# Keys and values projected through a PSUM bank of their own, the next tile's keys in four products spread over the slot

## The chip, the cores and the metric

The kernel runs on the 8 cores of one Trainium2 chip, two dies of four cores. Each core works on its own and exchanges nothing with the others. The metric is the device time of the slowest core, in microseconds (us). In what follows PE is TensorE, DVE VectorE, ACT ScalarE, POOL GpSimd and SP SyncE.

## What is computed

The block is a half-step feed-forward layer, a gated delta-rule attention and a second half-step feed-forward layer, each on a layer-normalised input and added to the residual. Nearly all of the time is the attention: 2 sequences of 2048 tokens, width 512, 16 heads with 128 key and 128 value channels, all float32.

```
q = short_conv(x @ Wq.T); k = short_conv(x @ Wk.T); v = short_conv(x @ Wv.T)    # causal, 4 taps, then silu
v_hat = k @ Wsv.T;  e = v_hat - v;  s = [|e|_2, |e|_1, 1 - cos(v_hat, v)]
beta = sigmoid(mlp_b(s));  amp = mlp_a(s)
g = -exp(A_log) * softplus(k / |k| * amp + dt_bias)
qn = q / |q|;  kn = k / |k|
per token:  S = S * exp(g_t);  delta = (v_t - k_t S) * b_t;  S = S + k_t (x) delta;  o_t = q_t S / sqrt(128)
o = o * rsqrt(mean(o*o) + eps) * norm_w * sigmoid(x @ Wg1.T @ Wg2.T + bg2);   out = o @ Wo.T
```

## The kernel before

A core owns one tile of 512 tokens of one sequence and needs outputs for it alone, but the state S comes from all the tokens before. So each core walks all four tiles of its sequence (zeros stand ahead where there are fewer), and the last of them is its "own". The work is cut into slots, one for each head and tile: 16 heads by 4 tiles. `head_body` writes one body of 16 slots (4 heads): it stands once as "first", is looped three times as "next", and a "tail" of 5 slots drains it. In a slot six stages run at once, each one tile further back: `project` (tile j), `mix` (j-1), `scores` (j-2), `inverse` (j-3), `chunks` (j-4), `finish` (j-5). The four engines each have an instruction list written out by hand for a slot, and run it strictly in that order; counting semaphores (`need(engine, signal, count)`) join them. There is no scheduler: what stands first in the list goes first, and an instruction that waits holds everything behind it on its engine.

What each stage does in a slot, with the lines of the profile:

- `project(j, x)` (L770): the 128 channels of q (own tile only), k and v of one head, each as four accumulated products of 128x128 weights with 128x512 inputs, a "slice" each. The output goes to one of two PSUM banks, `wide0` and `wide1`, that all 512-column outputs share in turn: the table `WIDE` gives the order, and `claim` waits until the last user of the bank was read. q, k, v, vT, v_hat, two coefficient spreads, the gate, o turned and k turned all pass through these two.
- `take_raw(j, x)` on ACT (L1075, L1076) reads that bank twice: a plain copy into `raw` and a copy scaled by the last tap. `conv_tap` on DVE (L1359) adds the other three taps, `silu_of` on ACT (L1084) follows. `turn_v` (L828) transposes v, `predict` (L793) makes v_hat. `square_*` on ACT (L1098) and `token_sums` on PE (L806, into a bank `sums` of its own) make the norms; `square_roots` (L1264, L1265) on ACT and `features` (up to L1405) on DVE end the stage. `hidden` and `weigh_hidden` on POOL start the next one from the features.
- `products(j, l)` (L851), l = 0 to 6, are the scores of level l; `pick` and `scale_up` (L1525) on DVE read them and scale the keys for the next level, so levels alternate between PE and DVE.
- `level_x(j, l)` (L868 and others), `take_x` on ACT (L1200), `grow(j, l)` (L896 and others), `take_n` on ACT and `turn_n` on DVE (L1538, L1542) invert the triangular matrix level by level in the banks `inv` and `acc`. `turn_n(j, 0)` (L1538) stands on DVE behind `features(j-1)`.
- `read_state(j, u)` (L936), `right_side` on DVE, `solve` (L948), `take_w` on ACT (L1246), `write_state` (L957) and `new_state` on DVE (L1568) are the recurrence over the four chunks u of 128 tokens.

On ACT a slot begins with `take_q_carry, take_raw(XQ), start_n, take_x(1), take_raw(XK)`. On SP the weights of the next head are loaded once per head (`wqkv`, 768 KB), and a body ends in a barrier.

Four slots make a head. They are named here by what only they have: the **q slot** (q projected, and the recurrence's output read), the **gate slot** (gate, output norm), the **scores slot** (query scores) and the **plain slot** (none of these).

Of the kernel before, what the change touches and what calls it, by code (L numbers as in the profile page):

```python
# [28 lines left out]
P = 128  # L29
# [171 lines left out]
def first_ffn(nc, sh, d, ident, bwT, half_bias, tabs, live, yT, g1T, wg1, x1):  # L201
# [4 lines left out]
    with ExitStack() as ctx:  # L206
# [136 lines left out]
WIDE = (("qc", "project"), ("q", "project"), ("k", "project"), ("v", "project"), ("vT", "project"), ("vhat", "project"),  # L343
        ("bc_a", "mix"), ("bc_c", "mix"), ("gate", "finish"), ("oT", "finish"), ("kT", "inverse"))
# [16 lines left out]
def head_body(nc, sh, d, h, mode, M, PS, Sm):  # L361
# [43 lines left out]
    proj = sig("proj", "project", 3, 2)  # L405
# [85 lines left out]
    def reader(j, name):  # L491

        if name in ("q", "k", "v"):
            return raw, nth((XQ, XK, XV), j, "qkv".index(name))
# [9 lines left out]
    def values(stage, j):  # L504

        return M["vT"][:, tile(stage, j) + NT * (head_of(stage, j) % 2), :]

# [104 lines left out]
    with nc.Block() as block:  # L612
# [139 lines left out]
        def _(pe):  # L752
# [8 lines left out]
            def project(j, x, slices=range(sh.kt)):  # L761
# [6 lines left out]
                out = claim(j, "qkv"[x]) if slices[0] == 0 else wide(j, "qkv"[x])  # L768
# [3 lines left out]
                if slices[-1] == sh.kt - 1:  # L772
                    mm.then_inc(Sm["proj"], 1)

# [21 lines left out]
            def token_sums(j):  # L796
# [3 lines left out]
                need(pe, sums_out, sums_out.upto(j - 1))  # L800
                for n, name in enumerate(SQUARES if own("project", j) else SQUARES[:1]):
# [169 lines left out]
            def out_products(j, piece):  # L971
# [8 lines left out]
                for n in range(piece * 2, piece * 2 + 2):  # L980
                    mm = pe.matmul(PS["sums"][:, 0:sh.width], M["o_all"][:, n, s * P:(s + 1) * P], M["wo"][:, n, :],
# [13 lines left out]

            for j in range(slots):
# [11 lines left out]
                grow(j, 1)  # L1008
                products(j, 2)
                write_state(j, 0)  # L1010
                project(j, XV, range(2, 3))
                level_x(j, 2)
# [4 lines left out]
                products(j, 3)  # L1017
                solve(j, 1)
# [4 lines left out]
                products(j, 4)  # L1023
                read_state(j, 2)
# [5 lines left out]
                grow(j, 4)  # L1030
                solve(j, 2)
                products(j, 5)
                token_sums(j)
                out_products(j, 5)
                write_state(j, 2)
                level_x(j, 5)
                read_state(j, 3)
                grow(j, 5)
                gate_rows(j)
                spread(j, "bc_c", 0, bc_c)  # L1040
                products(j, 6)
                out_products(j, 6)
                solve(j, 3)
                level_x(j, 6)
                turn_o(j)
                write_state(j, 3)
                turn_k(j)
# [3 lines left out]
        def _(act):  # L1051
# [7 lines left out]
            def take_raw(j, x):  # L1059
# [5 lines left out]
                need(act, proj, proj.at(j, nth((XQ, XK, XV), j, x)))  # L1065
# [3 lines left out]
                ps = wide(j, "qkv"[x])  # L1069
# [136 lines left out]
            def start_n(j):  # L1206
# [4 lines left out]
                need(act, t_out, t_out.upto(j - 1))  # L1211
                act.copy(part_n(1), near_block(tile("inverse", j), 0)).then_inc(Sm["n_out"], 1)
# [79 lines left out]
            for j in range(slots):  # L1292
# [12 lines left out]
                take_n(j, 2)  # L1305
                silu_of(j, XK)
# [28 lines left out]
                take_k(j)  # L1335
# [3 lines left out]
        def _(dve):  # L1339
# [273 lines left out]
            def add_out(j):  # L1613
# [4 lines left out]
                dve.tensor_tensor(M["x1"][:, s, :], M["x1"][:, s, :], PS["sums"][:, 0:sh.width], ALU.add).then_inc(Sm["out_added"], 1)  # L1618
# [78 lines left out]
    "proj raw q_carry q_carried carry conv silu vhat evh sq_act sq_pool sums sums_out roots feats hid hid_out mlp summed2 bexp coef amp "  # L1697
# [31 lines left out]
def attention(nc, sh, d, M):  # L1729

    with ExitStack() as ctx:
# [25 lines left out]
        PS = {"wide": [ps("wide0", [P, TT]), ps("wide1", [P, TT])], "sums": ps("sums", [P, TT]),  # L1757
              "prods": ps("prods", [P, TT]), "inv": ps("inv", [P, TT]), "acc": ps("acc", [P, TT]),
              "chain": ps("chain", [P, TT]), "o": ps("o", [P, TT])}
# [210 lines left out]
```

## Time and profile before

| | |
|---|---|
| median of 3 runs | 2718.7 us (2699.56 to 2776.36) |
| the profiled execution | 2716.95 us, span of its slowest core 2714.7 us |
| spans of the 8 cores in it | 2688.9 to 2714.7 us |
| mean granted TensorE clock of the slowest core | 0.750 |
| PE busy | 2321.0 us, 85% of the span |
| weight loads on PE | 1594.1 us, 59% |
| DVE busy | 1725.7 us, 64% |
| ACT busy | 1509.9 us, 56% |
| POOL busy | 991.1 us, 37% |
| DMA | 34.80 MB, mean 13 GB/s |

The granted clock is a share of 2.4 GHz: 1.0 is that, 0.5 is 1.2 GHz. The page's chain of work that ended last covers the last 27 us alone (the second feed-forward layer), so what sets the length of a slot has to be read from the timelines of the engines. A line number can be a helper's with many callers: L770 is every slice of q, k and v.

### The profile page before, as it was taken

How to read it: one execution, taken by the hardware profiler on the slowest of the kernel's cores; microseconds unless marked ns; L12 is line 12 of the kernel's file. 1: busy time of each engine (PE TensorE's matmuls, PEld its weight loads, DVE VectorE, ACT ScalarE, POOL GpSimd, SP SyncE). 2: the span in 40 equal slices, each digit the busy share in tenths (PEclk: the TensorE clock that was granted, in tenths of full speed). 3: DMA queues.
4: the chain of work that ended last, by engine and by line, in shares of the span. 5: the costliest groups of instructions: out<-in, count | busy, mean ns of one | idle time of the engine just before them, and what ended most of it. 6: DMA issues, size and time to landing. Idle time of an engine off the chain costs nothing. (4 is left out here: it accounts for less than half of the span.)

```text
span 2714.7 us, 97358 instructions; the slowest of 8 cores (2688.9 to 2714.7 us)
## 1 busy us (share of the span) xinstructions
PE 2321.0 (85%) x39432; PEld 1594.1 (59%) x39432; DVE 1725.7 (64%) x4996; ACT 1509.9 (56%) x4887; POOL 991.1 (37%) x1671
## 2 busy tenths in 40 slices
PE   4857898998889888998788898988889888988798
PEld 2435666666666666666556665666566565666553
DVE  4746667566675767666676767666576757577543
ACT  2255566565655666565556666565466656575521
POOL 1024443344334433444244433444244334434310
PEclk9977767666777677776888677776676777677799
DMA  3000000000000000000000000000000000000100
GB/s 121 12 1 14 2 15 3 15 3 2 15 2 15 2 16 2 15 2 3 16 2 15 2 15 3 14 4 3 16 2 15 2 15 3 2 15 3 65 3 35
DMA packets 16301, 34.80 MB, mean 13 GB/s; under 512 B 2528, under 2 KB 5472, under 8 KB 15456
## 3 DMA queue, kind: packets, MB, share of 16 engines
q1 hardware_dynamic: 15552, 27.10, 3.3%
q8 instruction: 319, 5.23, 0.8%
q14 instruction: 142, 1.16, 0.2%
q10 hardware_dynamic: 288, 1.31, 0.1%
HBM read 26.05 MB, written 2.36 MB: 10 GB/s over the span
## 5 line engine op out<-in xcount | busy, mean ns | idle before, releaser
L770 PE MATMUL h_ps_wide<-yT,wqkv 128*128 128x512 f32 x1152 | 665.6, 715 | 8.3 <-PEq L84 5.5
L1525 DVE TENSOR_TENSOR h_keys<-h_keys,h_decay_up 128x512 f32<-128x512 f32 x384 | 288.3, 751 | 157.1 <-PE h_ps_prods L851 157.0
L770 PEld LDWEIGHTS h_ps_wide<-yT,wqkv 128*128 128x128 f32 x1152 | 243.9, 231 | 237.1 <-issue 233.3
L851 PE MATMUL h_ps_prods<-h_keys 128*32 128x16 f32 (+1 forms) x11776 | 278.5, 205 | 77.2 <-issue 27.5
L851 PEld LDWEIGHTS h_ps_prods<-h_keys 128*32 128x32 f32 x11776 | 222.2, 126 | 177.8 <-issue 97.1
L1200 ACT COPY h_xl<-h_ps_inv 128x64 f32<-128x64 f32 x256 | 54.8, 214 | 463.1 <-PE h_ps_inv L868 463.0
L697 POOL TENSOR_TENSOR h_del<-h_u,h_del 128x512 f32<-128x512 f32 x64 | 81.3, 1270 | 575.1 <-DVE h_del L1465 575.1
L936 PE MATMUL h_ps_chain<-h_S,h_keys 128*128 128x128 f32 x480 | 143.9, 392 | 117.9 <-DVE h_S L1568 112.8
L660 POOL TENSOR_TENSOR h_sq_kk<-h_keys 128x512 f32<-128x512 f32 x64 | 82.0, 1281 | 342.3 <-ACT h_keys L1084 342.3
L936 PEld LDWEIGHTS h_ps_chain<-h_S,h_keys 128*128 128x128 f32 x480 | 99.7, 246 | 163.8 <-DVE h_S L1568 128.5
L957 PE MATMUL h_ps_chain<-h_w,h_kT 128*128 128x128 f32 x512 | 152.7, 389 | 43.5 <-ACT h_w L1246 42.8
L1075 ACT COPY h_raw<-h_ps_wide 128x512 f32<-128x512 f32 x144 | 84.4, 586 | 164.2 <-PE h_ps_wide L770 159.9
L679 POOL TENSOR_TENSOR h_hid<-h_feat,w 128x256 f32<-128x256 f32 x192 | 133.6, 696 | 103.4 <-DVE h_feat L1405 90.2
L1359 DVE SCALAR_TENSOR_TENSOR h_v<-h_raw,h_convw,h_v 128x512 f32<-128x512 f32 x192 | 155.9, 812 | 12.7 <-ACT h_v L1076 10.4
L688 POOL TENSOR_TENSOR h_hT<-h_hT,w 128x256 f32<-128x256 f32 x64 | 46.4, 726 | 316.4 <-ACT h_hT L1134 316.4
L1359 DVE SCALAR_TENSOR_TENSOR h_keys<-h_raw,h_convw,h_keys 128x512 f32<-128x512 f32 x192 | 143.5, 747 | 21.6 <-ACT h_keys L1076 20.8
L948 PE MATMUL h_ps_chain<-h_rhs,h_N 128*128 128x128 f32 x512 | 144.4, 371 | 2.9 <-DVE h_rhs L1556 2.8
L817 PE MATMUL h_ps_wide<-ident,h_coef 128*128 128x128 f32 x512 | 126.9, 396 | 20.1 <-ACT h_sq_hh L1098 17.6
L868 PEld LDWEIGHTS h_ps_inv<-h_T,h_near_pairs 32*32 32x32 f32 x8192 | 97.0, 116 | 73.8 <-issue 61.6
L957 PEld LDWEIGHTS h_ps_chain<-h_w,h_kT 128*128 128x128 f32 x512 | 96.9, 236 | 65.6 <-ACT h_w L1246 52.0
L1084 ACT ACTIVATE h_v<-h_v 128x512 f32<-128x512 f32 x64 | 40.3, 630 | 166.0 <-DVE h_v L1359 166.0
L1246 ACT COPY h_w<-h_ps_chain 128x128 f32<-128x128 f32 x256 | 67.0, 262 | 114.1 <-PE h_ps_chain L948 113.7
(233 smaller groups left out, 5596.8 us busy)
## 6 DMA issues: line engine op xcount, KB each, us to landing
wqkv<-in_wq SPq DMA_DIRECT2D x17, 256.0 KB, 2.8
wqkv<-in_wk SPq DMA_DIRECT2D x17, 256.0 KB, 3.2
wqkv<-in_wv SPq DMA_DIRECT2D x17, 256.0 KB, 4.5
yT<-in_wo SPq DMA_DIRECT2D x1, 4096.0 KB, 16.7
f_x<-in_x SPq DMA_DIRECT2D x3, 1024.0 KB, 9.2
ffn_w<-in_ffn_w SPq DMA_DIRECT2D x1, 1024.0 KB, 6.1
bwT_kept<-bwT SPq DMA_DIRECT2D x1, 1024.0 KB, 4.0
x<-in_x SPq DMA_DIRECT2D x1, 1024.0 KB, 14.6
```

Of the source, the lines that this page charges most:

```text
L660: pool.tensor_tensor(M["sq"]["kk"][:, :], k, k, ALU.mult).then_inc(Sm["sq_pool"], 1)
L679: pool.tensor_tensor(to, M["feat"][:, i % 2, :, c:c + 1].broadcast_to([P, NU, 2 * HID]), wide_of(c), ALU.mult)\
L770: mm = pe.matmul(out[:, :], M["wqkv"][:, n % 2, x, t * P:(t + 1) * P], M["yT"][:, t, i * TT:(i + 1) * TT], start=(t == 0), stop=(t == sh.k ...
L817: mm = pe.transpose(out[:, u * P:(u + 1) * P], M["coef"][:, col, u:u + 1].to_broadcast([P, P]), M["ident"][:, :])
L851: mm = pe.matmul(out, M["k"][:, i % 4, u * P + rows.start:u * P + rows.stop], right[:, :, u * per + first:u * per + first + n, 1, :], star ...
L868: mm = pe.matmul(flat(out[q, u * 16:u * 16 + 16], l), near_block(i, l)[q, cols], pairs(T[q, cols], l)[:, :, 0, :], start=True, stop=True)
L936: mm = pe.matmul(PS["chain"][:, 0:P], keys("chunks", j)[:, 0, u * P:(u + 1) * P], M["S"][:, u % 2, :], start=True, stop=True)
L948: pe.matmul(PS["chain"][:, P:2 * P], M["N"][:, i % 2, u * P:(u + 1) * P], M["rhs"][:, u % 2, :], start=True, stop=True).then_inc(Sm["wps"], 1)
L957: mm = pe.matmul(PS["chain"][:, 2 * P:3 * P], M["kT"][:, i % 2, u * P:(u + 1) * P], M["w"][:, u * P:(u + 1) * P], start=True, stop=True)
L1075: act.copy(M["raw"][:, x, TAPS - 1:TAPS - 1 + TT], ps[:, :])
L1359: dve.scalar_tensor_tensor(taps(i, x), M["raw"][:, x, t:t + TT], M["convw"][:, x * TAPS + t:x * TAPS + t + 1], taps(i, x), ALU.mult, ALU.a ...
L1525: dve.tensor_tensor(kk, kk, both_decays(dl, l), ALU.mult).then_inc(Sm["scaled"], 1)
```

## The change

- `WIDE` loses k and v; a bank `kv` of its own takes them (L770 of before is split: `project` for q and v, `project_next_keys` for k). To make room, the bank `sums` is given up: the token sums go to 128 columns of `acc`, the inverse's bank, and `out_products` of the tail writes into `kv`.
- The keys of tile j+1 are projected in slot j, one slice at a time at four places of its second half. The first body projects the keys of its first slot ahead of the loop.
- Since k and v share one bank, `project(j, XV)` waits until `take_raw(j, XK)` has read the keys (`raw`), and `project_next_keys` until `take_raw(j, XV)` has read the values.
- v moves to the slot's start (its first two slices stood behind `level_x(1)` and `read_state(0)`), `level_x(1)` ahead of q, `turn_k` from the end to behind `products(3)`; on ACT `take_k` moves to ahead of `silu_of(XK)`. `level_x` 2, 5 and 6, `grow` 1 and 5, `token_sums`, `gate_rows` move by a place or two.
- `token_sums` waits for `n_out` (the inverse's near part read), `start_n` for `sums_out` (the sums read).

```diff
-WIDE = (("qc", "project"), ("q", "project"), ("k", "project"), ("v", "project"), ("vT", "project"), ("vhat", "project"),
-        ("bc_a", "mix"), ("bc_c", "mix"), ("gate", "finish"), ("oT", "finish"), ("kT", "inverse"))
+WIDE = (("qc", "project"), ("q", "project"), ("kT", "inverse"), ("vT", "project"), ("vhat", "project"),
+        ("bc_a", "mix"), ("bc_c", "mix"), ("gate", "finish"), ("oT", "finish"))
...
-                out = claim(j, "qkv"[x]) if slices[0] == 0 else wide(j, "qkv"[x])
+                if x == XV:
+                    need(pe, raw, raw.at(j, nth((XQ, XK, XV), j, XK)))
+                    out = PS["kv"]
+                else:
+                    out = claim(j, "q")
...
+            def project_next_keys(j, t):
+
+                if mode == "tail":
+                    return
+                i, n = (j + 1) % NT, (j + 1) // NT
+                if n > 0:
+                    pe.wait_ge(Sm[f"w_loaded{n % 2}"], 48 * ((n + 1) // 2))
+                need(pe, raw, raw.upto(j))
+                mm = pe.matmul(PS["kv"][:, :], M["wqkv"][:, n % 2, XK, t * P:(t + 1) * P], M["yT"][:, t, i * TT:(i + 1) * TT],
+                               start=(t == 0), stop=(t == sh.kt - 1))
+                if t == sh.kt - 1:
+                    mm.then_inc(Sm["k_proj"], 1)
...
                 products(j, 0)
+                level_x(j, 1)
                 project_q_carry(j)
                 project(j, XQ)
-                project(j, XK)
+                project(j, XV, range(0, 2))
+                read_state(j, 0)
                 out_products(j, 0)
                 products(j, 1)
-                level_x(j, 1)
-                read_state(j, 0)
-                project(j, XV, range(0, 2))
+                grow(j, 1)
                 solve(j, 0)
...
                 need(act, t_out, t_out.upto(j - 1))
+                need(act, sums_out, sums_out.upto(j - 1))
                 act.copy(part_n(1), near_block(tile("inverse", j), 0)).then_inc(Sm["n_out"], 1)
...
                 take_n(j, 2)
+                take_k(j)
                 silu_of(j, XK)
...
+        PS["sums"] = PS["acc"][:, 256:384]
```

On PE, the start of a plain slot in the order before (L770 x4 are the four slices of k, x2 the first two of v):

```order
L851 MATMUL h_ps_prods<-h_keys 32x16 x16
L770 MATMUL h_ps_wide<-yT,wqkv 128x512 x4
L851 MATMUL h_ps_prods<-h_keys 32x16 x16
L868 MATMUL h_ps_inv<-h_T,h_near_pairs 32x16 x16
L936 MATMUL h_ps_chain<-h_S,h_keys 128x128
L770 MATMUL h_ps_wide<-yT,wqkv 128x512 x2
L948 MATMUL h_ps_chain<-h_rhs,h_N 128x128
```

and the same place in the changed kernel (L892 is `level_x`, L779 v, L960 `read_state`, L875 `products`, L920 `grow`):

```order
L875 MATMUL h_ps_prods<-h_keys 32x16 x16
L892 MATMUL h_ps_inv<-h_T,h_near_pairs 32x16 x16
L779 MATMUL h_ps_kv<-yT,wqkv 128x512 x2
L960 MATMUL h_ps_chain<-h_S,h_keys 128x128
L875 MATMUL h_ps_prods<-h_keys 32x16 x16
L920 MATMUL h_ps_acc<-h_near_pairs,h_xl 32x8x2 x16
L972 MATMUL h_ps_chain<-h_rhs,h_N 128x128
```

The four slices of k are gone from between the two levels of scores; `level_x(1)` and two slices of v stand there now.

On PE, the second half of a plain slot in the changed kernel, from the third `read_state` on (L792 is a slice of the next keys, L852 `turn_v`, L815 `predict`, L841 a spread, L972 `solve`, L898 `level_x(5)`):

```order
L792 MATMUL h_ps_kv<-yT,wqkv 128x512
L960 MATMUL h_ps_chain<-h_S,h_keys 128x128
L852 MATMUL h_ps_wide<-ident,h_v 128x128 x4
L815 MATMUL h_ps_wide<-wsv,h_keys 128x128 x4
L892 MATMUL h_ps_inv<-h_T,h_near_pairs 32x16 x16
L841 MATMUL h_ps_wide<-ident,h_coef 128x128 x4
L920 MATMUL h_ps_acc<-h_NC,h_xl 32x16 x16
L792 MATMUL h_ps_kv<-yT,wqkv 128x512
L972 MATMUL h_ps_chain<-h_rhs,h_N 128x128
L875 MATMUL h_ps_prods<-h_keys 32x32 x8
L898 MATMUL h_ps_inv<-h_T,h_mid_pairs 32x32 x8
```

Before, no row of 512 columns stood in this half of a plain slot; now four do (two are shown, the third stands ahead of the fourth `read_state`, the last behind the fourth `solve`), and `turn_k` has left its end.

## Rows read from the trace of the kernel before

**Rows 1.** Table by stretch: length, busy time of each engine, granted clock (PEclk).

```profile
core 2: us, PE busy (x) PEld busy (x) DVE busy (x) ACT busy (x) POOL busy (x), PEclk, DMA share, GB/s
172.00:2620.00 2448.00, 2133.46 (x38537) 1495.56 (x38535) 1603.10 (x4708) 1438.21 (x4703) 971.22 (x1613) 0.73 0.03 10
...
1558.00:1571.00 13.00, 11.51 (x344) 7.06 (x342) 8.69 (x19) 5.96 (x14) 3.29 (x5) 1.00 0.01 3
1572.00:1589.00 17.00, 16.36 (x208) 13.57 (x212) 10.10 (x36) 14.14 (x54) 8.01 (x13) 0.50 0.01 2
```

**Rows 2.** Timeline of PE: one run of k after a loop boundary, then a plain slot.

```profile
1330.43 6.40 PE L770 MATMUL h_ps_wide<-yT,wqkv 128*128 128x512 f32 x8
...
1554.07 5.52 PE L770 MATMUL h_ps_wide<-yT,wqkv 128*128 128x512 f32 x8
1559.52 0.44 PE L851 MATMUL h_ps_prods<-h_keys 128*32 128x16 f32 x32
...
1560.75 1.88 PE L770 MATMUL h_ps_wide<-yT,wqkv 128*128 128x512 f32 x4
...
1565.41 1.13 PE L770 MATMUL h_ps_wide<-yT,wqkv 128*128 128x512 f32 x2
...
1572.15 0.80 PE L936 MATMUL h_ps_chain<-h_S,h_keys 128*128 128x128 f32 x2 [1.91 <-DVE h_S L1568]
1572.74 1.06 PE L828 MATMUL h_ps_wide<-ident,h_v 128*128 128x128 f32 x4
```

**Rows 3.** Timeline of ACT, the same plain slot, with the roots at both its ends.

```profile
1553.32 0.20 ACT L1265 ACTIVATE h_root<-sum 128x12 f32<-128x12 f32 x1
...
1560.41 0.22 ACT L1200 COPY h_xl<-h_ps_inv 128x64 f32<-128x64 f32 x1 [5.87 <-PE h_ps_inv L868]
1560.65 0.59 ACT L1075 COPY h_raw<-h_ps_wide 128x512 f32<-128x512 f32 x1
1561.13 0.69 ACT L1076 ACTIVATE h_keys<-h_ps_wide,h_convw 128x512 f32<-128x512 f32 x1
...
1571.87 0.63 ACT L1084 ACTIVATE h_v<-h_v 128x512 f32<-128x512 f32 x1 [2.63 <-DVE h_v L1359]
...
1588.74 0.20 ACT L1265 ACTIVATE h_root<-sum 128x12 f32<-128x12 f32 x1
```

**Rows 4.** Timeline of DVE: a wait in the plain slot, the first transpose after it.

```profile
1560.05 0.69 DVE L1525 TENSOR_TENSOR h_keys<-h_keys,h_decay_up 128x512 f32<-128x512 f32 x1 [3.99 <-PE h_ps_prods L851]
...
1590.14 0.30 DVE L1538 STREAM_TRANSPOSE h_T<-h_near_pairs 128x128 f32<-128x128 f32 x1
```

**Rows 5.** Timeline of PE: the second level of scores in the three slots that follow.

```profile
1600.30 0.45 PE L851 MATMUL h_ps_prods<-h_keys 128*32 128x16 f32 x32
...
1637.83 0.45 PE L851 MATMUL h_ps_prods<-h_keys 128*32 128x16 f32 x32
...
1674.59 0.46 PE L851 MATMUL h_ps_prods<-h_keys 128*32 128x32 f32 x32 [1.15 <-DVE h_keys L1528]
```

**Rows 6.** Timeline of ACT: v's silu in the q slot, roots of three slots.

```profile
1612.81 0.63 ACT L1084 ACTIVATE h_v<-h_v 128x512 f32<-128x512 f32 x1 [1.60 <-DVE h_v L1359]
...
1630.99 0.20 ACT L1265 ACTIVATE h_root<-sum 128x12 f32<-128x12 f32 x1
...
1670.22 0.20 ACT L1265 ACTIVATE h_root<-sum 128x12 f32<-128x12 f32 x1
...
1705.71 0.20 ACT L1265 ACTIVATE h_root<-sum 128x12 f32<-128x12 f32 x1
```

**Rows 7.** Timeline of ACT: the same two marks in other slots, mostly at full clock.

```profile
1305.01 0.63 ACT L1084 ACTIVATE h_v<-h_v 128x512 f32<-128x512 f32 x1 [1.61 <-DVE h_v L1359]
...
1320.95 0.20 ACT L1265 ACTIVATE h_root<-sum 128x12 f32<-128x12 f32 x1
...
2192.85 0.63 ACT L1084 ACTIVATE h_v<-h_v 128x512 f32<-128x512 f32 x1 [2.63 <-DVE h_v L1359]
...
2208.39 0.20 ACT L1265 ACTIVATE h_root<-sum 128x12 f32<-128x12 f32 x1
```

More of the change, by code:

```diff
@@ L403, in nth @@
         return [e for e in order if x_of(e) in inputs(j)].index(key) + 1
-    proj = sig("proj", "project", 3, 2)
+    proj = sig("proj", "project", 2, 1)
+    k_proj = Signal(Sm["k_proj"], lambda j: 1 if mode != "tail" else 0)
     raw = sig("raw", "project", 3, 2)
@@ L506, in values, with keys_projected @@
         return M["vT"][:, tile(stage, j) + NT * (head_of(stage, j) % 2), :]
+    def keys_projected(j):
+        return k_proj.upto(j - 1) + (1 if mode == "first" else 0)
     def wide(j, name):
@@ L800, in token_sums @@
                 need(pe, sums_out, sums_out.upto(j - 1))
+                if runs("inverse", j):
+                    need(pe, n_out, n_out.at(j, NEAR))
                 for n, name in enumerate(SQUARES if own("project", j) else SQUARES[:1]):
@@ L994, in turn_o @@
                 mm.then_inc(Sm["o_turn"], 1)
+            if mode == "first":
+                for t in range(sh.kt):
+                    project_next_keys(-1, t)
             for j in range(slots):
                 products(j, 0)
+                level_x(j, 1)
                 project_q_carry(j)
                 project(j, XQ)
-                project(j, XK)
+                project(j, XV, range(0, 2))
+                read_state(j, 0)
                 out_products(j, 0)
                 products(j, 1)
-                level_x(j, 1)
-                read_state(j, 0)
-                project(j, XV, range(0, 2))
+                grow(j, 1)
                 solve(j, 0)
                 out_products(j, 1)
-                grow(j, 1)
+                project(j, XV, range(2, 3))
                 products(j, 2)
+                level_x(j, 2)
                 write_state(j, 0)
-                project(j, XV, range(2, 3))
-                level_x(j, 2)
                 project(j, XV, range(3, sh.kt))
@@ L1017, in _ @@
                 products(j, 3)
+                turn_k(j)
                 solve(j, 1)
@@ L1030, in _ @@
                 grow(j, 4)
+                project_next_keys(j, 1)
                 solve(j, 2)
                 products(j, 5)
-                token_sums(j)
+                level_x(j, 5)
                 out_products(j, 5)
                 write_state(j, 2)
-                level_x(j, 5)
+                token_sums(j)
+                grow(j, 5)
+                project_next_keys(j, 2)
                 read_state(j, 3)
-                grow(j, 5)
+                spread(j, "bc_c", 0, bc_c)
                 gate_rows(j)
-                spread(j, "bc_c", 0, bc_c)
                 products(j, 6)
                 out_products(j, 6)
+                level_x(j, 6)
                 solve(j, 3)
-                level_x(j, 6)
+                project_next_keys(j, 3)
                 turn_o(j)
                 write_state(j, 3)
-                turn_k(j)
                 grow(j, 6)
```

21 lines of the change are left out of this document (12 added, 9 removed).

## The prediction

> **What bounds the kernel now.** I read the table by stretch first, then the timelines of PE, ACT and DVE over one head, because the page's chain ends in the tail and a share of busy time is a mean over unlike halves. Between 172 and 2620 us the kernel does nothing but slots, and there the granted clock averages 0.73 [rows 1]. It isn't a mean of like values: in the first part of a plain slot it is 1.00 and in the second 0.50 [rows 1]. So in the second half of a slot PE runs at 1.2 GHz and is busy 16.36 of 17 us; in the first it runs at 2.4 GHz and waits.
>
> Three marks cut a slot. **R** is the start of the second root on ACT (L1265), **P** the start of the second level of scores on PE, **W** the start of v's silu on ACT. The plain slot: R 1553.32, P 1559.52, W 1571.87, next R 1588.74 [rows 2, 3], so R to P 6.2, P to W 12.35, W to R 16.9, in all 35.4 us.
>
> - R to P: PE does the four slices of k, 5.52 us in one piece [rows 2], while the features that R released are made. DVE then waits 3.99 us for the second level of scores, which stands behind k [rows 4].
> - P to W: DVE sets the pace. The slices of v end at 1566.54, ACT has copied them about 1.2 us later, and from there DVE's taps need 4.1 us to W. PE at last waits 1.91 us for the state [rows 2].
> - W to R: PE at half clock, ACT almost full (14.14 of 17 us) [rows 1].
>
> The other slots by the same marks [rows 3, 5, 6]: the q slot R to P 11.6 and P to R 30.7; the gate slot 6.8 and 32.4; the scores slot 4.4 and 31.1. A head takes 152.4 us, sixteen of them 2438. The sum below is made against the profiled execution, 2716.95 us with a span of 2714.7; the median of the runs, 2718.7, is 0.1% above, so I use them alike.
>
> **R to P: what is removed comes back as a wait.** k's slices leave, but v can't start before ACT has read the keys. That is a chain of one thing after another which k never was in: R, features, the first transpose at 1590.14, which is R + 1.4 and takes 0.3 [rows 3, 4]; `level_x(1)` with its 0.44 us and the handover, after which `take_x` starts 0.5 us later (as 1560.41 stands to L868 just behind the scores of 1559.52), so R + 2.3; then the two reads of the keys, 1560.65 to 1561.82, 1.2 us [rows 3]. With handovers v starts at R + 3.7. Nothing can pass it: behind v stand `read_state(0)` and the second scores, and for those DVE and, through `grow(1)`, ACT wait. Two slices of v cost 1.9 us at full clock [rows 2] and half of 6.40, so 3.2, at half clock [rows 2]; `read_state` 0.3 or 0.6 (1572.15 to 1572.74). So P comes at R + 5.9 with full clock and R + 7.5 with half. PE idles for two or three us just ahead, with only small products before that, and in the rows the clock has always fallen in such a place (half clock from behind the wait of 1.91 us on [rows 1, 2]). I take 7.5: 1.3 us worse than 6.2.
>
> The same in the others. Gate slot: its ACT and DVE work after R (output squares, new columns) puts the first transpose 1 us later, P at R + 8.5, +1.7. Scores slot: P stood at R + 4.4, because k was through before the features were; now 7.8, +3.4. q slot: `level_x(1)`, the carry and four slices of q (about 7.2 us, half of it at half clock), then on ACT the copies of q, `start_n`, `take_x` and the copies of k in a row, 2.9 us, then v: 14.6, +3.0.
>
> **P to W: gain.** k is already copied and two slices of v are done. What is left on PE to the end of v is a `grow`, a `solve` behind `right_side`, two slices, scores, `level_x(2)`, `write_state`: about 4.8 us after P at full clock where it was 7.0 (1566.54 less 1559.52 [rows 2]). Then 1.2 + 4.1 as before: P to W 10.15, a gain of 2.2. DVE's own work in the stretch is about 9 us, so it doesn't forbid that. In the scores slot DVE has more to do and I take half, 1.1; in the q slot 1.3.
>
> **W to R: gain, if the clock is full.** Three slices enter behind `read_state(2)` (2.8 us at full clock, 4.8 at half), `turn_k` leaves (0.6 or 1.0). At full clock ACT is the bound and the slices lie beside it. The bound from one side is the plain slot with clock 0.73 in this half, 15.5 us, and the q slot at nearly full clock, 15.9 [rows 7], against 16.9 and 18.2 [rows 3, 6]: gains of 1.3 and 2.2, for the gate slot 1.8 and the scores slot 1.3. From the other side, at half clock PE is full already and the two slices ahead of the last root's input add 3.2.
>
> **The moved k transposes, `take_k`, `token_sums` and the shared banks** I cost at nothing: ACT idles 2.63 us ahead of W [rows 3], which covers the 0.6 us of `take_k`; without that cover it is 0.6 a slot. The bank sums of DVE end long before `start_n`.
>
> **Where the clock decides.** Before, the dense 5.5 us of k bring it up in every slot. Now there are two slices of v behind an idle PE, then single slices 2 to 4 us apart.
>
> - A plain, gate or scores slot where the clock is full again right after v: plain +1.3 - 2.2 - 1.3 = -2.2; gate +1.7 - 2.2 - 1.8 = -2.3; scores +3.4 - 1.1 - 1.3 = +1.0; the q slot, where q brings it up, +3.0 - 1.3 - 2.2 = -0.5. A head: -4.0 us.
> - One where it isn't: PE bounds P to `read_state(2)` too. It was busy 10.7 of 12.6 us there at full clock; with one slice less, two small ones gone and `turn_k` in it is 9.6, of which three slices are 4.8 at half clock and the other 6.8 become about 10 (estimate: small products take 1.4 to 2 times as long). That is 15 instead of 12.6, and the root follows 15.5 later if the slice, state, transposes and v_hat in a row bring the clock back, 19 to 20 if not. Plain: 7.5 + 15 + 15.5 = 38 to 41.5, +2.5 to +6. I take +3.7 in the mean for each of the three, 11 for a head.
>
> I take the first in three slots of four: -0.5 + 0.75 x (-3.5) + 0.25 x 11 = -0.4 us a head, -6 us in all. **About 2710 us, no change that can be measured.** What the change takes out of the stretch up to P it puts back as the chain through the keys.
>
> **Rivals.**
>
> - *Faster, the clock holds.* The slices in the second half are what was missing there, and PE never falls back. Then P is at R + 5.9 in three slots and the q slot gains 1.5 more: -4.0 - 4.8 - 1.5 = -10.3 a head, 165 us, 2552. For it: the q slot of 1305 to 1321 ran its second half almost wholly at full clock without any slice in it [rows 7]. Against: the wait for the keys falls in every slot. Its weaker form, the clock falls at the slot's end but v always brings it back: -4.0 x 16 = -64, 2653.
> - *Slower, the clock stays down.* With no dense run left in three slots of four, v's two slices bring it up in half of them or fewer: at half, -0.5 - 1.75 + 5.5 = +3.2 a head, 2768; if never, +10.5 a head and 2885; and if it doesn't return behind `read_state(2)` either, +6 a slot: 17.5 a head, 2997. It decides from about half of the slots on. For it: in the plain slot v's transposes and v_hat, dense for 2.8 us behind 1572.74, didn't bring it up.
> - *It doesn't matter for the clock at all*, which keeps its 1.00 and 0.50 halves: P at R + 7.5, P to W 10.15, and W to R with 16.9 - 1.0 + 3.2 = 19.1 leave 36.8, +1.4 on a plain slot: about 2735.
>
> The Trainium skill (TensorE: Matmul & The Clock Gate, Part 4: PE-mode transpose) says that transposes don't count as activity that lifts the clock. The half at 0.50 is where the kernel has its transposes [rows 1, 2], so the trace agrees so far; by that rule taking `turn_k` out and putting real products in favours the first rival, 2552.
>
> **How the numbers follow.** The mixed clock with its neighbours (from two to nearly all slots of three back at full clock, and the unmoved clock) 0.41, reaching from 2665 to 2770; the weak form of the first rival 0.22, the strong one 0.14; slower 0.23. A few per cent are what a measurement of this kernel can tell, and within 2% means 2664 to 2773. So faster 0.36, same 0.41, slower 0.23. The range leaves out the strong rival's end and the slower rival beyond its first third: 2575 to 2840.
>
> **What would show it.** In a plain slot of the changed kernel: v starts 3.7 us behind the root, with PE idle ahead of it and ACT's copy of the keys as what it waited for; P at R + 7 to 8; DVE's wait ahead of L1525's second scaling still 3 us or more; v's last slice at P + 5 and W at P + 10; the granted clock up to 0.8 from 0.73 over the slots, at 1.0 in most second halves. The prediction is wrong if the clock is over 0.9 (first rival) or under 0.7 (second), or if P is within 6.5 us of R without it, since then the chain through the keys is shorter than I have it.

## The result: slower by 3.6%

| | kernel before | changed kernel |
|---|---|---|
| median | 2711.0 us (2699.6 to 2776.4, 4 runs) | 2804.8 us (2795.4 to 2813.5, 4 runs) |
| ratio to before | | 1.036, 95% interval 1.032 to 1.041 |
| profiled execution, span of its slowest core | 2717.0 us, 2714.7 | 2808.9 us, 2807.1 |
| granted clock of that core | 0.750 | 0.854 |
| PE busy | 2321.0 us (85%) | 2087.0 us (74%) |

The forecast was 2710 us and no change that can be measured. The time lies in the range given, but on the side that had a chance of 0.23, and not by the mechanism named for that side: that rival wanted a clock that stays down, and the clock went up. In some executions the cores of one die are granted less clock than the others and take some per cent longer (2776.4 us before is one), and the ratios leave these out.

Busy time by engine, from the page of the changed kernel, and below it the table by stretch (columns as in [rows 1]):

```profile
PE 2087.0 (74%) x39440; PEld 1355.9 (48%) x39440; DVE 1692.7 (60%) x4996; ACT 1504.6 (54%) x4887; POOL 978.1 (35%) x1671
```

```profile
core 2: us, PE busy (x) PEld busy (x) DVE busy (x) ACT busy (x) POOL busy (x), PEclk, DMA share, GB/s
172.00:2710.00 2538.00, 1899.42 (x38546) 1259.47 (x38544) 1570.11 (x4711) 1435.44 (x4709) 958.24 (x1613) 0.85 0.03 9
1604.00:1612.00 8.00, 4.40 (x38) 2.19 (x38) 2.37 (x11) 4.02 (x9) 5.13 (x8) 0.66 0.01 2
1612.00:1621.00 9.00, 7.40 (x244) 5.20 (x242) 7.49 (x20) 3.33 (x10) 0.00 (x0) 0.93 0.01 3
1622.00:1638.00 16.00, 14.36 (x242) 10.32 (x240) 10.69 (x34) 13.38 (x51) 9.04 (x17) 0.89 0.01 3
```

The instructions are the same in number (39440 on PE, where 39432 were) and the clock rose from 0.73 to 0.85 over the slots [rows 1], so PE is busy 234 us less. The kernel is 92 us longer all the same: PE waits more than it has gained. The second half of this plain slot runs at 0.89, where the one of [rows 1] had 0.50.

The plain slot on PE. It is R 1604.21, P 1612.15, W 1621.77, next R 1638.27, to be read beside [rows 2]:

```profile
1605.97 0.44 PE L892 MATMUL h_ps_inv<-h_T,h_near_pairs 32*32 32x16 f32 x32 [2.18 <-DVE h_T L1572]
1608.04 3.75 PE L779 MATMUL h_ps_kv<-yT,wqkv 128*128 128x512 f32 x4 [1.63 <-ACT h_keys L1109]
1611.59 0.63 PE L960 MATMUL h_ps_chain<-h_S,h_keys 128*128 128x128 f32 x2
1612.15 0.63 PE L875 MATMUL h_ps_prods<-h_keys 128*32 128x16 f32 x32
...
1616.20 1.02 PE L779 MATMUL h_ps_kv<-yT,wqkv 128*128 128x512 f32 x2
...
1633.79 0.68 PE L904 MATMUL h_ps_inv<-h_T,h_far_pairs 64*64 64x64 f32 x8
1634.39 0.49 PE L972 MATMUL h_ps_chain<-h_rhs,h_N 128*128 128x128 f32 x2
```

and on ACT, to be read beside [rows 3]:

```profile
1604.21 0.20 ACT L1299 ACTIVATE h_root<-sum 128x12 f32<-128x12 f32 x1
...
1606.49 0.22 ACT L1233 COPY h_xl<-h_ps_inv 128x64 f32<-128x64 f32 x1 [1.53 <-PE h_ps_inv L892]
1606.72 0.59 ACT L1108 COPY h_raw<-h_ps_kv 128x512 f32<-128x512 f32 x1
1607.20 0.69 ACT L1109 ACTIVATE h_keys<-h_ps_kv,h_convw 128x512 f32<-128x512 f32 x1
...
1621.77 0.63 ACT L1117 ACTIVATE h_v<-h_v 128x512 f32<-128x512 f32 x1 [0.63 <-DVE h_v L1393]
...
1632.93 0.26 ACT L1260 COPY h_N<-h_ps_inv 32x128 f32<-32x128 f32 x1
1633.21 0.25 ACT L1262 COPY h_N<-h_ps_inv 32x128 f32<-32x128 f32 x1
1634.92 0.27 ACT L1280 COPY h_w<-h_ps_chain 128x128 f32<-128x128 f32 x1 [1.45 <-PE h_ps_chain L972]
...
1638.27 0.20 ACT L1299 ACTIVATE h_root<-sum 128x12 f32<-128x12 f32 x1
```

Up to W it goes as the forecast says. PE waits for the transpose (2.18 us), then for the keys' reading (1.63), and v starts 3.8 us behind the root. On DVE the second scaling of the keys waits for the scores:

```profile
1612.85 0.69 DVE L1559 TENSOR_TENSOR h_keys<-h_keys,h_decay_up 128x512 f32<-128x512 f32 x1 [5.90 <-PE h_ps_prods L875]
```

Behind W there is a wait on ACT that was 0.44 us in the kernel before and is 1.45 here: the copy of the solved chunk (`take_w(3)`, L1280) waits for `solve(3)` (L972), which PE reaches only behind `level_x(6)` (L904). By the program that level needs what POOL fills and the block that ACT copies at L1260 and L1262. In this slot PE comes to it straight from the scores and doesn't idle ahead of it; one slot earlier PE sits idle for 1.22 us there. The same copy before, at the end of the slot of [rows 3], and PE's order there:

```profile
1584.55 0.80 PE L948 MATMUL h_ps_chain<-h_rhs,h_N 128*128 128x128 f32 x2
1585.28 1.11 PE L880 MATMUL h_ps_inv<-h_T,h_far_pairs 64*64 64x64 f32 x8
...
1585.39 0.27 ACT L1246 COPY h_w<-h_ps_chain 128x128 f32<-128x128 f32 x1 [0.44 <-PE h_ps_chain L948]
```

Over the whole program, from the list of waits (engine, line, what it waited for; total, times, longest), first before, then after:

```profile
DVE h_keys L1525 <- PE h_ps_prods L851: 157.0, 69, 5.9
ACT h_w L1246 <- PE h_ps_chain L948: 113.7, 124, 5.8
```

```profile
ACT h_w L1280 <- PE h_ps_chain L972: 430.7, 178, 6.4
DVE h_keys L1559 <- PE h_ps_prods L875: 329.0, 68, 8.2
...
PE h_ps_kv L779 <- ACT h_keys L1109: 125.2, 64, 4.4
PE h_ps_inv L892 <- DVE h_T L1572: 115.4, 53, 3.3
...
ACT h_raw L1108 <- PE h_ps_wide L779: 95.1, 16, 6.4
```

The three marks in each slot, as medians over the slots between 400 and 2500 us of the two traces (R to P, P to W, W to next R, and the median of the whole slot, so that the three don't always add up to it; in us), with what the forecast's first case (clock full again behind v) said of each difference:

| slot | before | after | difference | forecast |
|---|---|---|---|---|
| q | 12.1, 12.5, 17.1: 41.8 | 16.6, 10.3, 16.7: 43.7 | +4.5, -2.2, -0.4: +1.9 | +3.0, -1.3, -2.2 |
| gate | 6.7, 12.8, 19.6: 39.2 | 8.1, 12.4, 20.9: 41.5 | +1.4, -0.4, +1.3: +2.3 | +1.7, -2.2, -1.8 |
| scores | 4.4, 13.3, 17.6: 35.5 | 8.4, 12.0, 16.7: 37.1 | +4.0, -1.3, -0.9: +1.6 | +3.4, -1.1, -1.3 |
| plain | 6.4, 12.4, 16.4: 35.4 | 7.9, 9.6, 16.5: 34.4 | +1.5, -2.8, +0.1: -1.0 | +1.3, -2.2, -1.3 |

By columns, for a head: R to P +11.4 us (forecast +9.4), P to W -6.7 (-6.8), W to R +0.1 (-6.6). The sum is +4.8 us a head, 77 us in sixteen; the rest of the 92 lies outside what medians show, in slots that are longer than their kind and in the first and last. The first two columns came as forecast but for the q slot, the third didn't come at all, though the clock it was made to hang on did: its median over the stretch from W to R is 1.00 in the q, scores and plain slots and 0.89 in the gate slot.

### The profile page after: what moved, and what is told of

Read it like the earlier page. It is cut to its first block and busy times, and to the rows that moved or that the text cites. A ratio compares the mean times of both kernels' runs of the same rounds, so it can differ in the third digit from the quotient of the medians.

```text
span 2807.1 us, 97702 instructions; the slowest of 8 cores (2781.0 to 2807.1 us)
## 1 busy us (share of the span) xinstructions
PE 2087.0 (74%) x39440; PEld 1355.9 (48%) x39440; DVE 1692.7 (60%) x4996; ACT 1504.6 (54%) x4887; POOL 978.1 (35%) x1671
## 5 line engine op out<-in xcount | busy, mean ns | idle before, releaser
L779 PE MATMUL h_ps_kv<-yT,wqkv 128*128 128x512 f32 x512 | 384.1, 872 | 125.2 <-ACT h_keys L1109 125.2
L792 PE MATMUL h_ps_kv<-yT,wqkv 128*128 128x512 f32 x520 | 307.4, 677 | 8.2 <-PEq L84 5.5
L875 PEld LDWEIGHTS h_ps_prods<-h_keys 128*32 128x32 f32 x11776 | 196.6, 123 | 233.1 <-issue 150.2
L875 PE MATMUL h_ps_prods<-h_keys 128*32 128x16 f32 (+1 forms) x11776 | 247.6, 201 | 82.3 <-DVE h_near_pairs L1532 34.7
L1280 ACT COPY h_w<-h_ps_chain 128x128 f32<-128x128 f32 x256 | 67.8, 265 | 430.8 <-PE h_ps_chain L972 430.7
L892 PE MATMUL h_ps_inv<-h_T,h_near_pairs 32*32 32x16 f32 x8192 | 122.6, 186 | 145.4 <-DVE h_T L1572 115.4
L779 PEld LDWEIGHTS h_ps_kv<-yT,wqkv 128*128 128x128 f32 x512 | 119.3, 269 | 212.0 <-issue 172.0
L960 PEld LDWEIGHTS h_ps_chain<-h_S,h_keys 128*128 128x128 f32 x480 | 104.7, 227 | 165.2 <-issue 98.4
L892 PEld LDWEIGHTS h_ps_inv<-h_T,h_near_pairs 32*32 32x32 f32 x8192 | 96.7, 114 | 171.8 <-DVE h_T L1572 143.6
L972 PE MATMUL h_ps_chain<-h_rhs,h_N 128*128 128x128 f32 x512 | 120.3, 319 | 41.7 <-DVE h_rhs L1590 32.7
L1602 DVE SCALAR_TENSOR_TENSOR h_S<-h_S,h_chunk_decay,h_ps_chain 128x128 f32<-128x128 f32 x240 | 82.4, 343 | 96.3 <-PE h_ps_chain L981 69.7
L981 PE MATMUL h_ps_chain<-h_w,h_kT 128*128 128x128 f32 x512 | 122.1, 321 | 12.7 <-ACT h_w L1280 7.3
L1393 DVE SCALAR_TENSOR_TENSOR h_q<-h_raw,h_convw,h_q 128x512 f32<-128x512 f32 x48 | 35.8, 746 | 155.0 <-ACT h_q L1109 155.0
L972 PEld LDWEIGHTS h_ps_chain<-h_rhs,h_N 128*128 128x128 f32 x512 | 87.4, 202 | 83.7 <-DVE h_rhs L1590 37.5
## 6 DMA issues: line engine op xcount, KB each, us to landing
yT<-in_wo SPq DMA_DIRECT2D x1, 4096.0 KB, 13.3
```

The lines of the kernel that those rows point to most:

```text
L779: mm = pe.matmul(out[:, :], M["wqkv"][:, n % 2, x, t * P:(t + 1) * P], M["yT"][:, t, i * TT:(i + 1) * TT], start=(t == 0), stop=(t == sh.k ...
L792: mm = pe.matmul(PS["kv"][:, :], M["wqkv"][:, n % 2, XK, t * P:(t + 1) * P], M["yT"][:, t, i * TT:(i + 1) * TT], start=(t == 0), stop=(t = ...
L875: mm = pe.matmul(out, M["k"][:, i % 4, u * P + rows.start:u * P + rows.stop], right[:, :, u * per + first:u * per + first + n, 1, :], star ...
L892: mm = pe.matmul(flat(out[q, u * 16:u * 16 + 16], l), near_block(i, l)[q, cols], pairs(T[q, cols], l)[:, :, 0, :], start=True, stop=True)
L960: mm = pe.matmul(PS["chain"][:, 0:P], keys("chunks", j)[:, 0, u * P:(u + 1) * P], M["S"][:, u % 2, :], start=True, stop=True)
L972: pe.matmul(PS["chain"][:, P:2 * P], M["N"][:, i % 2, u * P:(u + 1) * P], M["rhs"][:, u % 2, :], start=True, stop=True).then_inc(Sm["wps"], 1)
```

## The experiments

The kernel before took 2708 to 2710 us beside each of them, except beside the last pair. "Slots" are medians as above.

**1. solve(3) back ahead of level_x(6).** In the changed kernel:

```diff
-                level_x(j, 6)
                 solve(j, 3)
+                level_x(j, 6)
```

> Only solve(3) goes back ahead of level_x(6) on TensorE, as it stood before the change. Theory A (the second half of a slot is bound by ScalarE, and its take_w(3) now waits for a solve that stands behind the last scores, behind level_x(6) and so behind GpSimd's fill): the wait of ScalarE for L972 at the slot's end (1.45 us in a plain slot, 2.77 in the gate slot) nearly goes, v's silu to roots falls from 16.5 to 15.5 us in the plain slot, 60 to 80 us in all, about 2735. Rival B (the three slices of keys in that half are what costs it): no change, 2795 to 2810.

Measured: 2691.6 us, 0.994 of before (0.991 to 0.997), 113 us under the changed kernel: more than expected. Over W to R the slots are 15.7, 18.0, 15.6 and 15.0 us (q, gate, scores, plain), that is 1.4, 1.6, 2.0 and 1.4 under those of before, 6.4 us a head. The forecast had 6.6. In its trace of ACT, at the end of a plain slot, the wait is gone:

```profile
1559.12 0.26 ACT L1260 COPY h_N<-h_ps_inv 32x128 f32<-32x128 f32 x1
1559.40 0.26 ACT L1262 COPY h_N<-h_ps_inv 32x128 f32<-32x128 f32 x1
1559.56 0.25 ACT L1280 COPY h_w<-h_ps_chain 128x128 f32<-128x128 f32 x1
```

So one swap of two groups on PE takes back the whole loss and a little more. Not all of it is gained behind W: R to P of the q slot falls too, from 16.6 to 13.5 us, with the clock between R and W at 0.93 where it was 0.81.

**2. ACT reads the keys' bank at the slot's head.** In the changed kernel (and the places in the order of the three inputs that follow from it):

```diff
+                take_raw(j, XK)
                 take_q_carry(j)
                 take_raw(j, XQ)
                 start_n(j)
                 take_x(j, 1)
-                take_raw(j, XK)
```

> Only ScalarE's reading of the keys goes to the head of its slot, ahead of the carry, q's reading, start_n and take_x(1); the keys have been ready since the slot before. Theory A (the chain roots, features, transpose, level_x(1), take_x(1), keys read, v): v starts 1.6 us earlier in three slots and 1.7 to 2.7 in the q slot; TensorE's wait for the keys (125 us over 64 slots) falls to under 20; 90 to 110 us less, about 2700. Rival C (the time to the second scores doesn't set the slot, since VectorE or GpSimd do): under 30 us less.

Measured: 2711.3 us, 1.002 of before (1.000 to 1.004), 94 us under the changed kernel, as expected. PE's wait for the keys falls from 125.2 to 13.9 us in all; R to P is 12.9, 7.1, 6.7 and 5.9 us where it was 16.6, 8.1, 8.4 and 7.9. The chain that the forecast says "nothing can pass" is real in the changed kernel, and it is a choice of order on ACT: the keys were ready long before.

**3. The second level of scores ahead of v.** In the changed kernel:

```diff
                 project_q_carry(j)
                 project(j, XQ)
+                products(j, 1)
                 project(j, XV, range(0, 2))
                 read_state(j, 0)
-                out_products(j, 0)
-                products(j, 1)
```

(`out_products(j, 0)` goes ahead of `level_x(j, 1)`.)

> Only the second level of scores goes ahead of the two slices of v and read_state(0), the rest of the changed kernel as it is. VectorE's wait of 5.9 us for these scores shrinks to under 3, but v itself comes no earlier. Theory A': what sets the slot from here is v (its taps end the first half), so the gain is only what VectorE no longer has to do behind the scores, 0.5 to 1.5 us a slot, 30 to 100 us, 2705 to 2775. Rival D (the scores' level chain sets it): 3 us a slot, 190 us, about 2615.

Measured: 2739.6 us, 1.012 of before (1.007 to 1.018), 65 us under the changed kernel. R to P falls to 12.9, 3.6, 4.4 and 2.8 us, over a head 17.3 us less (23.7 against 41.0), but P to W grows by 12.7 (57.0 against 44.3): v now comes after, and most of what P gains is waited out at W.

**4. The change's banks and spread keys, with the order of before.** The change's PE order is taken back but for the keys: four slices of the next keys at similar places, `token_sums` behind `level_x(5)`, `turn_k` at the end.

```diff
                 products(j, 0)
                 project_q_carry(j)
                 project(j, XQ)
-                project(j, XK)
                 out_products(j, 0)
                 products(j, 1)
                 level_x(j, 1)
                 read_state(j, 0)
                 project(j, XV, range(0, 2))
...
                 products(j, 4)
+                project_next_keys(j, 0)
                 read_state(j, 2)
```

> The changed kernel with the bank of its own and the keys of the next tile in four single products, but all else on TensorE in the order of before: v behind level_x(1) and read_state(0), level_x behind solve, turn_k and take_k at the slot's end; token_sums stay in the inverse's bank behind level_x(5). Theory A: v stood behind the second scores before, so ScalarE's reading of the keys is hidden by them, and what is left of the change is a gain: second scores at root + 2.5 to 3 us in place of 6.2, but v starting at root + 4 all the same; 2640 to 2720. Rival B (the slices in the second half cost what they save): 2780 to 2830.

Measured: 2746.3 us, 1.014 of before (1.004 to 1.024), between the two ranges, so neither theory had it. P comes early (2.8 us behind R in the plain slot), but P to W is 16.0 us there and 16.8 in the scores slot, against 12.4 and 13.3 in the kernel before. With the keys' slices gone from the front, the second scores stand ahead of v and ahead of `level_x(1)`, and they now find DVE's scaled keys unfinished; the list of waits has what PE didn't wait for before to this extent:

```profile
PEld h_ps_prods L875 <- DVE h_keys L1559: 169.4, 64, 4.2
...
PE h_ps_prods L875 <- DVE h_keys L1559: 149.1, 63, 4.1
```

The keys' 5.5 us [rows 2] had stood ahead of them and covered that; this is read from the trace and the order, and no run isolates it. So both orders of the front have a price once the cover is gone, and the change's own order (v first) isn't the cause of all that it costs there.

**5. Edits 1 and 2 together.**

> The changed kernel with both edits that helped alone: solve(j, 3) back ahead of level_x(j, 6), and ScalarE reading the keys' bank at the slot's head, ahead of the query's carry. Theory A: they act in different stretches (the first on the stretch from v's silu to the next root, 15.0 where it was 16.5 us in plain slots, the second from the root to the second level of scores, 5.9 where it was 7.9), so they add: 2805 - 113 - 94 = about 2600, 2580 to 2630. Rival B: a time saved at the slot's head is waited out again at its end (ScalarE's own run of work there, or decay), so that they overlap: 2650 to 2690.

Measured: 2639.6 us, 0.972 of before (0.966 to 0.979). The two don't add: 165 us of 207. It is between the theories. The plain slot has both in full (4.4, 9.9, 15.0: 30.7 us), but in the q and scores slots what P gains is taken back ahead of W (12.2 and 13.8 where edit 1 alone had 10.3 and 12.0).

**6. The same swap as in 1, the other way, in the kernel before.** Nothing else is touched: no slice, no bank.

```diff
-                solve(j, 3)
                 level_x(j, 6)
+                solve(j, 3)
```

> The kernel before with one thing changed: solve(j, 3) behind level_x(j, 6) instead of ahead of it, as the change has it, no slice of keys and no bank moved. Theory A: the order alone costs, since ScalarE's copy of the solved chunk (take_w 3) then waits for a product behind one that waits for the rescaled inverse; ScalarE's idle time at that copy, 113.7 us in the kernel before, goes above 200, and the time rises by 60 to 110 us, to 2770 to 2820. Rival B: it costs only together with the keys' slices between them or with the later start of that level: within 20 us of before, 2690 to 2730, with idle time at the copy under 160.

Measured: 2776.5 us, 1.024 of before (1.019 to 1.029), 68 us more, with the clock where it was (0.746; 0.73 over the slots). W to R grows by 6.0 us a head (76.7 for 70.8), and R to P falls by 1.0. The wait at the copy goes to 207.9 us:

```profile
ACT h_w L1246 <- PE h_ps_chain L948: 207.9, 132, 5.0
```

and at the end of a plain slot PE and ACT read:

```profile
1614.84 1.08 PE L880 MATMUL h_ps_inv<-h_T,h_far_pairs 64*64 64x64 f32 x8 [0.99 <-POOL h_N L715]
1615.85 0.79 PE L948 MATMUL h_ps_chain<-h_rhs,h_N 128*128 128x128 f32 x2
```

```profile
1616.68 0.27 ACT L1246 COPY h_w<-h_ps_chain 128x128 f32<-128x128 f32 x1 [1.71 <-PE h_ps_chain L948]
```

The order alone costs, without any of the rest of the change. In these rows PE waits 0.99 us at a level whose operand POOL has yet to make, `solve(3)` stands behind it, and ACT's own last stretch before the roots starts from that product. In the plain slot of the changed kernel shown above PE doesn't wait there, and what the swap puts ahead of `solve(3)` is the level's own length, 0.6 us.

**7. Three of the four slices of the next keys left out.** In the changed kernel; only the last product stands, with start and stop, so the keys are wrong.

```diff
                 if mode == "tail":
                     return
+                if t < sh.kt - 1:
+                    return
```

> The changed kernel with three of the four products that project the next tile's keys left out (only the last one stands, so the keys are wrong; the output is not the reference's). [...] Theory A: they lie beside ScalarE's work, and the clock doesn't hang on them: time within 25 us of the changed kernel, 2780 to 2830, granted clock 0.82 to 0.88. Rival B: they are in the way of the chunk chain: 2740 to 2775 at the same clock. Rival C: they hold the clock: granted clock under 0.80 and a time of 2830 to 2900.

Measured: 2841.4 us, 1.048 of before (1.041 to 1.054): 37 us more than the changed kernel, with less to compute. The granted clock of the slowest core falls from 0.854 to 0.774 (0.774 to 0.783 over the eight), and on core 2 over the slots from 0.85 to 0.76:

```profile
172.00:2500.00 2328.00, 1713.13 (x34683) 1196.92 (x34682) 1422.21 (x4307) 1322.64 (x4336) 870.81 (x1477) 0.76 0.03 8
```

The medians of the second halves are 0.80, 0.65, 0.90 and 0.80 where the changed kernel has 1.00, 0.89, 1.00 and 1.00. This is what the expectation called rival C. So the slices hold the clock in the second half, and by this they pay for more than their own time, which is about 1 us each at full clock (1.02 for the last, 1634.72 in the changed kernel), some 190 us for the 192 left out. It doesn't part the two effects (fewer products, lower clock); 37 us is what both come to.

**8. Edits 1, 2 and 3 together.**

> The changed kernel with solve(j, 3) ahead of level_x(j, 6), ScalarE reading the keys' bank at the slot's head, and the second level of scores ahead of v's first slices on TensorE. If all three add: 2805 - 113 - 94 - 65 = about 2533. If reading the keys early and scoring early cure the same lateness, which is what I expect since both act on the wait for the keys' bank: 2590 to 2620, within 15 us of the kernel with the other two edits. If scores ahead of v make v late once it no longer waits: 2630 to 2660.

Measured: 2613.1 us, 0.964 of before (0.959 to 0.970). Edit 3 adds 26 us to the other two, of its 65 alone. The time lies in the range expected (2590 to 2620), the gain is more than the 15 us named with it. It and edit 2 act in large part on the same lateness, but not wholly.

**9. The query ahead of the inverse's first level.** In the changed kernel:

```diff
-                level_x(j, 1)
                 project_q_carry(j)
                 project(j, XQ)
+                level_x(j, 1)
```

> The changed kernel with the query's carry and its four products (once a head) ahead of level_x(j, 1), as they stood ahead of the inverse's first level in the kernel before. It asks why the q slot's stretch from the second root to the second level of scores takes 16.6 us where the forecast had 14.6. Theory A: in the changed kernel they sit behind a level that waits for VectorE's transpose, so the stretch falls by about 2 to 4 us in 16 slots: 2740 to 2775 us. Rival B: level_x(1) late costs as much as it gives, since the keys' reading hangs on it: 2790 to 2820, with the wait for the keys' bank grown. Rival C: the 2 us were the half clock at which those products run, after the slot before ended idle (in the kernel with solve(3) moved back the stretch was 13.5 at 0.93): nothing changes but their place, 2795 to 2815.

Measured: 2707.3 us, 0.997 of before (0.994 to 1.000): 97 us under the changed kernel, far more than any of the theories had. The other slots are within 0.7 us of theirs; the q slot goes from 43.7 to 37.9 us, its R to P from 16.6 to 9.9. The same place on PE in the two, first the changed kernel (R 1481.17), then this one (R 1590.03):

```profile
1482.93 0.44 PE L892 MATMUL h_ps_inv<-h_T,h_near_pairs 32*32 32x16 f32 x32 [2.18 <-DVE h_T L1572]
1483.30 1.62 PE L804 MATMUL h_ps_wide<-yT,wqkv 128*128 128x3 f32 x8
1484.78 6.48 PE L779 MATMUL h_ps_wide<-yT,wqkv 128*128 128x512 f32 x8
1493.90 3.63 PE L779 MATMUL h_ps_kv<-yT,wqkv 128*128 128x512 f32 x4 [2.64 <-ACT h_keys L1109]
```

```profile
1589.65 1.23 PE L804 MATMUL h_ps_wide<-yT,wqkv 128*128 128x3 f32 x8
1590.74 4.47 PE L779 MATMUL h_ps_wide<-yT,wqkv 128*128 128x512 f32 x8
1595.14 0.47 PE L892 MATMUL h_ps_inv<-h_T,h_near_pairs 32*32 32x16 f32 x32
1597.95 2.02 PE L779 MATMUL h_ps_kv<-yT,wqkv 128*128 128x512 f32 x4 [2.33 <-ACT h_keys L1109]
```

In the changed kernel eight microseconds of ready work stand behind a wait for the first transpose, and the query's four run at half clock (6.48 us, as 6.40 in [rows 2]), as do v's first slices (3.63). Ahead of it they fill that wait, and run at nearly full clock (4.47 and 2.02). ACT's reads of the query, then of the keys, then v itself follow each other, so all of it shifts. Of the 6.7 us by which R to P is shorter, these rows put 4.0 on faster products (0.4 for the carry, 2.0 for the query, 1.6 for v) and leave 2.7 for the place.

**10. All four edits.**

> The same edit in the kernel with all three other edits (2613 us), where the keys' bank is read at the slot's head and so no longer hangs on level_x(1). Theory A: the q slot (40.3 us) loses 2 us or more: 2570 to 2600. Rival B: no gain, since the first level of the inverse is then late for the features: 2605 to 2640.

Measured: 2556.0 us (2551.5 to 2564.6), 0.944 of before (0.940 to 0.949), 57 us under number 8, below the 2570 to 2600 expected, and the fastest of all. The slots are 36.8, 36.3, 36.5 and 30.9 us. Its granted clock is 0.872, hardly above the changed kernel's: with the same products and near the same clock, order alone is worth 249 us.

**11 and 12. The four slices of the next keys in one piece**, in kernel 10, at the place of the first of them and at that of the last:

```diff
                 products(j, 4)
                 project_next_keys(j, 0)
+                project_next_keys(j, 1)
+                project_next_keys(j, 2)
+                project_next_keys(j, 3)
                 read_state(j, 2)
```

> The kernel with all four edits (2556 us), its four products of the next tile's keys in one piece at the place of the first of them (behind products(j, 4)). It asks whether spreading them matters, or only that they have a bank of their own and stand in the slot's second half. Theory A: the spread matters for the clock, as leaving three out did: the granted clock falls from 0.87 to under 0.83 and the time rises by 30 us or more, over 2585. Rival B: one piece of 2 us there delays v's transposes behind it in the chain to the last root by about 1 us a slot: 2600 to 2640 at an unchanged clock. Rival C: the piece lies beside ScalarE's work as the single products do: within 20 us, 2536 to 2576.

> The same with all four at the place of the last of them (behind solve(j, 3), ahead of the output's transposes). Theory A: the second half loses what holds its clock until its end: granted clock under 0.83 and over 2585 us. Rival B: 2 us in one piece ahead of write_state(j, 3) and grow(j, 6), from which ScalarE's take_x(6) and the roots follow, cost 1 to 1.5 us a slot: 2620 to 2660. Rival C: hidden, 2536 to 2576.

Measured: 2694.7 and 2688.4 us for the piece at the first place, 2770.4 and 2774.5 at the last, two executions of each and so without an interval. The kernel before took 2707 to 2742 us on this chip, which isn't the chip of kernel 10. Against the 2556 of kernel 10 that is about 135 and 216 us. The rivals that priced a delay alone (2600 to 2640, 2620 to 2660) were far too low. Theory A holds by its marks (over 2585 us, and a granted clock of the slowest core of 0.804 and 0.809, under 0.83), and the stretches tell that it isn't the clock of the second half alone. With the early piece, W to R takes 18.8, 19.8, 17.0 and 17.7 us where kernel 10 has 15.7, 18.0, 15.6 and 15.0, at 0.77 to 0.88 instead of 0.88 to 1.00. With the late one W to R takes 16.4, 20.2, 16.8 and 15.1 us, and it is R to P that grows most, 12.0 us in the q slot for 7.4 and 31.6 over a head for 19.8, while P to W stays near what it was (54.6 for 55.7). Clock and delay aren't told apart here.

## Why the prediction was wrong

**R to P: right, but for the q slot.** "V starts 3.7 us behind the root": 3.8. "P at R + 7 to 8": 7.9. DVE's wait ahead of its second scaling, "3 us or more": 5.90, in the row above. The gate slot +1.4 for +1.7, the scores slot +4.0 for +3.4. Number 2 shows the cause, since the wait for the keys goes with the early reading. The q slot is +4.5 where the forecast had +3.0. It had counted four slices of q with half of them at half clock; they ran at half clock all through (6.48 us), and the forecast didn't price that they now begin 2 us later, behind a level that waits for DVE. Number 9 shows what their place costs in all, 97 us, the slower clock with it. The place isn't the only way to lose that clock: with number 1, which leaves them where they are, the stretch takes 13.5 us, under the 14.6 of the forecast. The question of what is queued behind a waiting instruction was asked of v and not of the query.

**P to W: right in the sum, -6.7 for -6.8.** v's last slice ends at P + 5.1 (forecast P + 5), W is at P + 9.6 (10.15). The gate slot gave 0.4 where 2.2 had been counted. There ACT waits 6.12 us at L1305 for the output's variance (1693.51), with its later work queued behind. Over the program this wait is 88.3 us in 15 times, where the one before (L1271) was 1.0 us; it is the largest of the new waits that no experiment goes for, and in kernel 10 it still stands at 54.2. That it takes the gain of this slot is argued from the trace, not tried.

**W to R: this is the step that failed.** "At full clock ACT is the bound and the slices lie beside it": the gain was put at 1.3, 2.2, 1.8 and 1.3 us. The clock came, and the gain was nil (+0.1 us a head for -6.6). That the slices do lie beside ACT's work is seen from number 1, which has them and the gain. The step takes ACT as the bound and overlooks that ACT's last copy of a solved chunk hangs on PE's order, which the change turned round: `level_x(6)` ahead of `solve(3)`. No term of the sum is about this swap, and it isn't among the moves that the prediction names as costed at nothing either: it went unpriced without a word. Number 6 prices it in the kernel before at 68 us, number 1 in the changed kernel at 113. Putting it right gives W to R of 15.7, 18.0, 15.6 and 15.0 us, against bounds of 15.9 for the q slot and 15.5 for the plain one that the forecast had read from [rows 7]. So the size in all was right (6.4 us a head for 6.6, not slot by slot), and what hid it was the swap.

**The clock: better than taken.** The forecast took the full clock in three slots of four; the second halves have it in most, and 0.89 is the lowest of the four medians. With that the forecast's own sum is -4.0 us a head, 2653 us. Against these 2653 the miss is 152 us, and numbers 1 and 9, each alone worth 113 and 97, are enough for it. The two together weren't run alone, and they share something, since number 1 already shortens the q slot's R to P by 3.1 us. By the forecast's marks, "up to 0.8" was 0.85, and neither bound (0.9, 0.7) was crossed.

**The rivals.** "The clock holds" had the clock nearly right and the time wrong by 250 us. The Trainium skill (TensorE: Matmul & The Clock Gate, Part 4: PE-mode transpose) had been read as favouring it, as real products enter the half in which the transposes stand. As to the clock the trace agrees as far as it goes: number 7, which takes three of the four products out and leaves the transposes, falls from 0.85 to 0.76. No run takes the transposes out and keeps the rest. As to the time, kernel 10 stands at 2556, near the rival's 2552, but that is chance: it has four edits of the order that the rival's sum doesn't have, and P at R + 2.8 in the plain slot instead of R + 5.9. The slower rival had the right sign for a reason that the trace denies, and "clock unmoved" is ruled out.

**The costs at nothing.** The shared bank of `token_sums` and the moved `take_k` show no wait among those of the changed kernel listed above; whether banks alone cost anything wasn't tried.

## What to carry to other kernels

A change that takes a dense block out of an in-order engine's queue also takes away the cover of every wait behind it, so go through the new order and ask at each instruction that can wait which ready work stands behind it and who waits for that. Two neighbours swapped, each of about 1 us or less, cost 68 to 113 us of 2700 here, and a run of ready products behind a 2 us wait cost 97. A better clock need not be a better time: here it took 234 us off what PE does, and the time was set by what waited for PE.

## What was not expected of the hardware

- The granted clock went up from 0.73 to 0.85 over the slots with the same products, only placed elsewhere, while PE's busy share fell from 85% to 74% and the kernel got slower. Here PE's mean busy share didn't tell its clock.
- Fewer products made the kernel slower: without three 512-column products a slot, 0.854 became 0.774 and 2805 us became 2841.
- Four products of 512 columns in one piece instead of four places took kernel 10 from 2556 to about 2691 or 2772 us, with the clock at 0.80 and 0.81 for 0.87.
